# Routes of each adapter written to its 16 rows by eight transfers inside SBUF, in place of a product with a constant matrix

## The chip, the cores and the metric

The kernel runs on one core of one Trainium2 chip. The metric is device time in microseconds (us) of one execution; lower is better. A core has a matrix engine (TensorE, PE in the rows), a vector engine (VectorE, DVE), a scalar engine (ScalarE, ACT), GpSimd (POOL) and SyncE (SP), which here only issues transfers. They run their own instruction streams and meet at semaphores. SBUF is the working memory of 128 partitions; PSUM holds what the matrix engine writes, in 8 banks.

## What is computed

Eight batches of 256 tokens by 512 features. A cross attention with 16 heads and 4 key heads is added to x under a gate; then this adapter layer, under a second gate:

```python
def _L0_ffn_ref(x, A, B, W, bias):        # A (64, 16, 512), B (64, 512, 16)
    TOPK = 4
    vecs = jnp.einsum('arh,bsh->bsar', A, x)
    arrows = jnp.linalg.norm(vecs, axis=-1)
    _, idx = jax.lax.top_k(arrows, TOPK)
    routes = jax.nn.one_hot(idx, arrows.shape[-1], dtype=x.dtype).sum(-2) / TOPK
    v = jnp.einsum('bsa,bsar->bsr', routes, vecs)
    delta = jnp.einsum('bsa,ajr,bsr->bsj', routes, B, v)
    base = jnp.einsum('bsh,jh->bsj', x, W) + bias
    return base + delta
```

For each token the 4 of 64 adapters with the longest 16-vector are picked. The routes are 0 or 1 (the division by 4 sits in a constant); they mask the vectors, and later they mask the sum of the picked vectors on its way to the product with B.

## The kernel before

The work is a pipeline over batches, written out by hand for each engine. Step i does the attention of batch i (called A in the code), the adapter layer of batch i-1 (F, with f = i-1) and the query and key preparation of batch i+1 (N). Steps 1 to 5 are a loop with the same body; steps 0, 6, 7 and 8 are written apart, step 7 without N, step 8 with the adapter layer alone. Eight steps, 1 to 8, hold the adapter layer. The order on an engine is the order in which `step` writes it, so an instruction that waits holds back everything behind it on that engine.

Four names matter. `vecs` is [128, 8, 256]: the 64 adapters times 16 ranks on 8 chunks of 128 partitions, by 256 tokens. `chosen` is the mask by token, made by VectorE in `route` (L890); the matrix engine transposes it (`mask_transposed`, L511) and ScalarE copies it out of PSUM as `chosenT` (L738), bf16, with the row of adapter 8j+a of chunk j at partition 32 (j // 2) + 8 (j % 2) + a. `spread` is [128, 8, 256] in bf16: each row of `chosenT` repeated on the 16 partitions of its adapter. Before the change `spread` is made by eight products with the 0/1 matrix `expand` (`mask_spread`, L519, two in one bank) and four copies on ScalarE (L749).

Who uses `spread`: `choose` on VectorE multiplies it into `vecs` (four instructions, L900), then adds up the chunks (L905, L907, L909), and ScalarE may then overwrite `vecs` with the queries of the next batch (L768). Behind `choose`, VectorE has the sums and quotients of the attention (L919 to L937), the low parts of the queries (L959), the two products of `spread` with the sum (L947), the residual and its statistics (L975 to L988), the low part of the next `yT` (L1082) and the result (L994). The matrix engine takes from these the projection (`project`, L416), the products with B (`delta_high`, `delta_low`, L416) and, in the next step, `adapter_vecs` with `yT_hi` and `yT_lo` (L416).

Six PSUM banks go round in the order of the list `UNITS`; `bank_of` gives unit k of the list the bank k mod 6, and `take` on the matrix engine waits until the unit that held the bank has been read. Through this `adapter_vecs(2)` waits for the maxima of score unit 7, which VectorE takes (L869). SyncE issues, in this order in a step: `values`, `x_res`, two rows of shifts after `minus_ready` (L368), the next x and context (L331, L333), 24 transfers inside SBUF that stack queries and keys (L225, L230), two stores.

## Time and profile before

| what | value |
|---|---|
| median of 3 runs | 487.39 us (486.79 to 487.55) |
| the profiled execution, its own time | 487.68 us |
| its span in the trace | 485.9 us |
| TensorE busy | 436.7 us (90%), 2678 products |
| VectorE busy | 388.2 us (80%) |
| ScalarE busy | 153.1 us (32%) |
| GpSimd busy | 132.1 us (27%) |
| first score product of steps 2, 3, 4, 5, 6 | 131.53, 184.66, 237.68, 290.67, 343.67 us |
| granted TensorE clock | 0.989 of full speed over the span |

Differences between executions are read against the median; terms taken from the trace belong to the profiled execution, which is 0.3 us over the median and 1.8 us longer than its span. The loop steps are alike: 53.0 us each. The examples below are from the step that begins at 184 us (step 3). The busy share of TensorE is not a sign that it is the bound: what counts is which wait ends last at each place.

### The profile page before, as it was taken

To read this page: it belongs to the slowest core of one execution; us is meant where nothing else is said; L and a number is where in the kernel's file an instruction comes from. 1 tells how busy PE (TensorE), PEld (TensorE's weight loads), DVE (VectorE), ACT (ScalarE), POOL (GpSimd) and SP (SyncE) were. 2 spreads that over 40 slices of the span, in tenths; PEclk is the share of its full clock that TensorE was granted. 3 is DMA by queue.
4 is the path that set the end of the run, shared out by engine and by line. 5 is a ranking of instruction groups with operands and counts; after the bars stand their busy time and mean duration, and the time that the engine had idled before them with its cause. 6 is when DMAs were issued, how large, how long until landed. Compare 5 with 4: busy or idle time off the path is not lost.

```text
span 485.9 us, 8506 instructions
## 1 busy us (share of the span) xinstructions
PE 436.7 (90%) x2678; PEld 332.2 (68%) x2678; DVE 388.2 (80%) x1129; ACT 153.1 (32%) x295; POOL 132.1 (27%) x128
## 2 busy tenths in 40 slices
PE   0246877999999999999999999999999999999997
PEld 0134247856796588848896679758885799568875
DVE  5979988869896989879996989698987974596062
ACT  0453531371026401370127202550227112710320
POOL 3474653050222223051404032222205111502100
PEclk9999897999999999999999999999999999999999
DMA  6875263011521053103511152105400351000001
GB/s 208 313 163 194 98 152 81 31 57 42 141 78 55 0 132 127 40 16 81 135 43 55 38 130 91 55 0 120 136 7 1 77 141 45 2 2 37 8 1 43
DMA packets 23445, 38.59 MB, mean 79 GB/s; under 512 B 4672, under 2 KB 11968, under 8 KB 23424
## 3 DMA queue, kind: packets, MB, share of 16 engines
q1 hardware_dynamic: 21888, 33.74, 25.2%
q10 hardware_dynamic: 1152, 4.19, 2.3%
q0 software_dynamic: 384, 0.39, 0.4%
q8 instruction: 11, 0.18, 0.2%
q14 instruction: 10, 0.08, 0.1%
HBM read 18.25 MB, written 4.19 MB: 46 GB/s over the span
## 4 chain that ended last, share of the span: by engine, by line
PE 48%; issue 20%; DVE 15%; POOL 8%; ACT 6%; DMA 2%; PEldq 0%; SPq 0%; PEld 0%; POOLq 0%; DVEq 0%; ACTq 0%
PE bank L416 21%; PE acc L416 13%; PE bank L442 6%; POOL probs L1130 4%; ACT probs L697 4%; POOL r_rms L1139 3%; PE bank L536 2%; PE bank L467 2%; DVE stats L801 2%; ACT spread L749 1%; DMA vecs<-in_kw 1%; PE bank L503 1%; DVE yT_lo L1082 1%; DVE roped L841 1%; DVE x_out L994 1%
## 5 line engine op out<-in xcount | busy, mean ns | idle before, releaser
L1130 POOL TENSOR_SCALAR_AFFINE_SELECT probs<-probs 128x512 f32<-128x512 f32 x64 | 53.2, 862 | 126.0 <-ACT probs L697 125.9
L869 DVE CUSTOM_DVE_ANT_0 probs<-bank,const 128x128 f32<-128x128 f32 (+1 forms) x256 | 74.1, 351 | 9.5 <-PE bank L442 8.1
L697 ACT ACTIVATE probs<-bank 128x512 f32<-128x512 f32 x96 | 50.9, 675 | 25.3 <-PE bank L503 25.3
L721 ACT ACTIVATE probs<-bank 128x512 f32<-128x512 f32 x32 | 19.1, 598 | 109.4 <-PE bank L416 109.4
L442 PE MATMUL bank<-k_stack,q_stack 96*128 96x256 f32 x256 | 42.6, 310 | 10.4 <-PEq L438 6.7
L1139 POOL TENSOR_TENSOR r_rms<-r_rms,minus_half 128x1 f32<-128x1 f32 x16 | 21.5, 1345 | 108.4 <-DVE r_rms L983 108.4
L442 PEld LDWEIGHTS bank<-k_stack,q_stack 96*128 96x128 f32 x256 | 36.9, 210 | 15.1 <-PEq L438 7.6
L416 PE MATMUL bank<-yT_hi,w_a_hi 128*128 128x256 f32 x256 | 41.6, 285 | 0.0
L416 PE MATMUL bank<-yT_hi,w_a_lo 128*128 128x256 f32 x256 | 41.1, 283 | 0.0
L416 PE MATMUL bank<-yT_lo,w_a_hi 128*128 128x256 f32 x256 | 41.0, 283 | 0.0
L787 ACT CAST yT_hi<-bank 128x512 fp32r<-128x512 f32 x16 | 9.4, 587 | 97.0 <-PE bank L427 97.0
L503 PE MATMUL bank<-q_stack,k_stack 97*128 97x512 f32 x96 | 36.3, 470 | 3.3 <-DMA q_stack<-minus_max 2.8
L900 DVE TENSOR_TENSOR vecs<-vecs,spread 128x512 f32<-128x512 f32 x32 | 20.0, 685 | 23.4 <-ACT spread L749 23.4
L416 PEld LDWEIGHTS bank<-yT_hi,w_a_hi 128*128 128x128 f32 x256 | 35.4, 191 | 0.7 <-DVE maxima L869 0.4
L416 PEld LDWEIGHTS bank<-yT_lo,w_a_hi 128*128 128x128 f32 x256 | 35.2, 191 | 0.0
L416 PEld LDWEIGHTS bank<-yT_hi,w_a_lo 128*128 128x128 f32 x256 | 35.2, 191 | 0.0
L416 PE MATMUL acc<-w_b_hi,u_hi 128*128 128x512 f32 x128 | 34.3, 390 | 0.1
L416 PE MATMUL acc<-w_b_lo,u_hi 128*128 128x512 f32 x128 | 34.3, 389 | 0.0
L416 PE MATMUL acc<-w_b_hi,u_lo 128*128 128x512 f32 x128 | 33.3, 402 | 0.0
L1121 POOL TENSOR_TENSOR x_out<-x_res,gated_bias 128x1024 f32<-128x1024 f32 x8 | 20.4, 2548 | 36.2 <-DMA out<-x_out 19.6
L503 PEld LDWEIGHTS bank<-q_stack,k_stack 97*128 97x128 f32 x96 | 18.2, 205 | 16.0 <-ACT spread L749 8.0
L416 PEld LDWEIGHTS acc<-w_b_hi,u_hi 128*128 128x128 f32 x128 | 23.9, 188 | 5.5 <-DVE u_hi L947 0.5
(129 smaller groups left out, 837.7 us busy)
## 6 DMA issues: line engine op xcount, KB each, us to landing
q_stack<-vecs SPq DMA_DIRECT2D x96, 128.0 KB, 2.4
x_next<-in_x SPq DMA_DIRECT2D x8, 512.0 KB, 3.6
x_res<-in_x SPq DMA_DIRECT2D x8, 512.0 KB, 3.5
out<-x_out SPq DMA_DIRECT2D x16, 256.0 KB, 2.0
k_stack<-roped SPq DMA_DIRECT2D x84, 32.0 KB, 1.9
probs<-in_weights ACTq DMA_DIRECT2D x3, 512.0 KB, 8.6
ctx_next<-in_ctx SPq DMA_DIRECT2D x8, 128.0 KB, 3.4
in_yT<-in_weights ACTq DMA_DIRECT2D x2, 512.0 KB, 6.7
```

The lines of the kernel that those rows point to most:

```text
L416: ins = nc.tensor.matmul(out, l, r, start=(first and k == 0), stop=(last and k == len(terms) - 1), skip_group_check=True)
L442: ins = nc.tensor.matmul(ps[:, k * SEQ:(k + 1) * SEQ], q_stack[0:SHIFT_ROW, h, t * P:(t + 1) * P], k_stack[0:SHIFT_ROW, h // GROUP, :], st ...
L467: ins = nc.tensor.matmul(ps[q * HD:(q + 1) * HD, 0:SEQ], pick[:, parity * HD:(parity + 1) * HD], squares[:, 2 * q + parity, :], start=(par ...
L503: nc.tensor.matmul(ps[:, :], k_stack[0:SHIFT_ROW + 1, g, kb * P:(kb + 1) * P], q_stack[0:SHIFT_ROW + 1, g * GROUP:(g + 1) * GROUP, t * P:( ...
L536: ins = nc.tensor.matmul(ps[g * HD:(g + 1) * HD, :], l, pr, start=(kb == 0), stop=(kb == t), skip_group_check=True)
L697: nc.scalar.activation(to, bank("st", u)[:, :], ACT.Exp).then_inc(S["exp_done"], 1)
L721: nc.scalar.activation(squares[:, 2 * v:2 * v + 2, :], ps, ACT.Square).then_inc(S["squared"], 1)
L869: dve.tensor_tensor_reduce(slot, ps[:, k * SEQ:k * SEQ + keys], mask[:, 2 * P - keys:2 * P], 1.0, LOWEST, ALU.add, ALU.max, maxima[:, t * ...
L900: dve.tensor_tensor(part, part, spread[:, 2 * v:2 * v + 2, :], ALU.mult).then_inc(S["picked"], 1)
L1121: pool.tensor_tensor(x_out[:, :, :], x_res[:, :, :], gated_bias[:, :].unsqueeze(1).broadcast_to([P, TILES, DIM]), ALU.add).then_inc(S["bia ...
L1130: pool.affine_select(out=block_, in_=block_, compare_op=ALU.is_ge, fill=0.0, base=0, pattern=[[0, GROUP], [1, P]], channel_multiplier=-1). ...
L1139: pool.tensor_tensor(r_rms[:, t:t + 1], r_rms[:, t:t + 1], minus_half[:, 0:1], ALU.pow).then_inc(S["y_rooted"], 1)
```

## The change

`expand`, its load and its conversion, the four units `spread` of the bank order, the eight products and the four copies are gone. In their place, `spread_routes` issues eight transfers from `chosenT` to `spread`, one for each chunk: the source has 8 partitions, each read 16 times (256 bf16 values, 512 bytes), the destination 128 partitions. Four are issued by SyncE, after the two shift transfers and ahead of the load of the next x, and four by ScalarE, directly behind the copy to `chosenT`. `choose` waits for the first four before its first multiplication and for the second four before its third.

```diff
-    u += [("F", "spread", v) for v in range(4)] + [("A", "st", n) for n in range(6, 12)]
+    u += [("A", "st", n) for n in range(6, 12)]
...
+        def spread_routes(eng, f, js, name):
+
+            wait(eng, "chosenT_ready", f)
+            for j in js:
+                row = HD * (j // 2) + (j % 2) * PER_CHUNK
+                eng.dma_start(spread[:, j, :], chosenT[row:row + PER_CHUNK, :].unsqueeze(1).broadcast_to(
+                    [PER_CHUNK, RANK, SEQ])).then_inc(S[name], 16)
...
@@ block.sync @@
-                    sp.dma_start(expand_f, a["const"][:, slice(*CONST_COLS["expand"])]
-                                 ).then_inc(S["expand_loaded"], 16)
...
+                if "F" in here:
+                    spread_routes(sp, i - 1, range(0, 4), "spread_low")
                 if "X" in here and "F" in here:
                     wait(sp, "k_roped", i + 1)
                     load_x(i + 2)
...
@@ block.tensor @@
-                    for v in range(4):
-                        mask_spread(v)
...
@@ block.scalar @@
                     nc.scalar.copy(chosenT[:, :], bank("maskT", 0)[:, :].bitcast(BF16)[:, 0:SEQ]
                                    ).then_inc(S["chosenT_ready"], 1)
+                    spread_routes(act, f, range(4, 8), "spread_high")
...
-                if "F" in here:
-                    for v in range(4):
-                        wait(act, "spread_done", f, v + 1)
-                        nc.scalar.copy(spread[:, 2 * v:2 * v + 2, :],
-                                       bank("spread", v)[:, :].rearrange("p (k t) -> p k t", k=2)
-                                       ).then_inc(S["spread_ready"], 1)
...
@@ block.vector @@
             def choose(f, add):
+                wait(dve, "vecs_ready", f)
                 for v in range(4):
-                    wait(dve, "spread_ready", f, v + 1)
-                    if v == 0:
-                        wait(dve, "vecs_ready", f)
+                    if v % 2 == 0:
+                        wait(dve, ("spread_low", "spread_high")[v // 2], f)
```

What stands in a row on ScalarE in the loop, from the copy to `chosenT` on (L697 and, after the change, L690 are the exponentials; the line numbers of the two kernels differ). Before:

```order
L738 COPY chosenT<-bank 128x256 [waits maskT_done]
L211 REGISTER_ALU
L697 ACTIVATE probs<-bank 128x512 [waits st_done]
L211 REGISTER_ALU
L697 ACTIVATE probs<-bank 128x512 [waits st_done]
L749 CAST spread<-bank 128x512 [waits spread_done] x4
```

After:

```order
L728 COPY chosenT<-bank 128x256 [waits maskT_done]
L236 DMA spread<-chosenT 128x1x256 [waits chosenT_ready]
L236 DMA spread<-chosenT 128x1x256 x3
L209 REGISTER_ALU
L690 ACTIVATE probs<-bank 128x512 [waits st_done]
L209 REGISTER_ALU
L690 ACTIVATE probs<-bank 128x512 [waits st_done]
```

The four copies stood behind two exponentials; the four issues stand ahead of them.

On VectorE in the loop, from the mask on. Before:

```order
L890 TENSOR_SCALAR chosen<-replaced 128x8x16 [waits route_step]
L211 ISA
L211 REGISTER_ALU [waits spread_ready]
L900 TENSOR_TENSOR vecs<-vecs,spread 128x512 [waits vecs_ready]
L211 REGISTER_ALU
L900 TENSOR_TENSOR vecs<-vecs,spread 128x512 [waits spread_ready]
L211 REGISTER_ALU
L900 TENSOR_TENSOR vecs<-vecs,spread 128x512 [waits spread_ready] x2
L905 TENSOR_TENSOR vecs<-vecs 128x1024 [waits picked]
```

After:

```order
L875 TENSOR_SCALAR chosen<-replaced 128x8x16 [waits route_step]
L209 ISA
L209 ISA [waits vecs_ready]
L885 TENSOR_TENSOR vecs<-vecs,spread 128x512 [waits spread_low]
L885 TENSOR_TENSOR vecs<-vecs,spread 128x512
L885 TENSOR_TENSOR vecs<-vecs,spread 128x512 [waits spread_high]
L885 TENSOR_TENSOR vecs<-vecs,spread 128x512
L890 TENSOR_TENSOR vecs<-vecs 128x1024 [waits picked]
```

Each multiplication waited for one copy; now the first waits for four transfers and the third for the other four.

On the matrix engine at the start of a loop step, the score products and the first product of `adapter_vecs(0)`. Before:

```order
L442 MATMUL bank<-k_stack,q_stack 128x256 [waits yT_lo_ready]
L442 MATMUL bank<-k_stack,q_stack 128x256
L211 REGISTER_ALU
L442 MATMUL bank<-k_stack,q_stack 128x256 [waits yT_lo_ready]
L442 MATMUL bank<-k_stack,q_stack 128x256
L442 MATMUL bank<-k_stack,q_stack 128x256 [waits x1_ready]
L442 MATMUL bank<-k_stack,q_stack 128x256
L442 MATMUL bank<-k_stack,q_stack 128x256 [waits x1_ready]
```

After:

```order
L447 MATMUL bank<-k_stack,q_stack 128x256 [waits quotient_ready]
L447 MATMUL bank<-k_stack,q_stack 128x256
L209 REGISTER_ALU
L447 MATMUL bank<-k_stack,q_stack 128x256 [waits quotient_ready]
L447 MATMUL bank<-k_stack,q_stack 128x256
L447 MATMUL bank<-k_stack,q_stack 128x256 [waits yT_lo_ready]
L447 MATMUL bank<-k_stack,q_stack 128x256
L447 MATMUL bank<-k_stack,q_stack 128x256 [waits yT_lo_ready]
```

With four units fewer the banks fall otherwise from step to step: the waits for `yT_lo` move from the first two score units to the third and fourth.

## Rows read from the trace of the kernel before

**Rows 1.** Waits of VectorE, 202 to 238 us: us in total, times, longest

```profile
DVE vecs L900 <- ACT spread L749: 3.0, 1, 3.0
DVE scratch L988 <- POOL r_rms L1139: 0.9, 2, 0.4
DVE norms L877 <- PE bank L477: 0.7, 1, 0.7
```

**Rows 2.** Timeline, VectorE, step 3: start us, us, what, [idle before]

```profile
205.94 0.23 DVE L890 TENSOR_SCALAR chosen<-replaced 128x128 bf16<-128x128 f32 x1
...
209.21 2.50 DVE L900 TENSOR_TENSOR vecs<-vecs,spread 128x512 f32<-128x512 f32 x4 [3.04 <-ACT spread L749]
211.74 1.54 DVE L905 TENSOR_TENSOR vecs<-vecs 128x1024 f32<-128x1024 f32 x1
213.31 1.00 DVE L907 TENSOR_TENSOR vecs<-vecs 128x512 f32<-128x512 f32 x1
```

**Rows 3.** Timeline, VectorE, after the maxima of score unit 7

```profile
192.96 0.68 DVE L839 TENSOR_TENSOR roped<-scratch,q_cos 128x512 f32<-128x512 f32 x1
```

**Rows 4.** Timeline, TensorE: start of step 3 and of `adapter_vecs(2)`

```profile
184.06 1.58 PE L442 MATMUL bank<-k_stack,q_stack 96*128 96x256 f32 x8 [0.44 <-DVE yT_lo L1082]
...
193.09 0.75 PE L416 MATMUL bank<-yT_hi,w_a_hi 128*128 128x256 f32 x4
```

**Rows 5.** Timeline, ScalarE, around the copy to `chosenT`, step 3

```profile
207.22 0.40 ACT L738 COPY chosenT<-bank 128x256 bf16<-128x256 bf16 x1
...
208.43 2.12 ACT L749 CAST spread<-bank 128x512 bf16<-128x512 f32 x4
210.33 3.18 ACT L697 ACTIVATE probs<-bank 128x512 f32<-128x512 f32 x6
```

**Rows 6.** Timeline, TensorE: the eight products, and the attention that follows

```profile
207.83 1.05 PE L519 MATMUL bank<-chosenT,expand 128*128 128x256 bf16 x8
...
215.05 1.92 PE L536 MATMUL bank<-probs,ones 128*32 128x512 f32 x16
```

**Rows 7.** Timeline, GpSimd: the last three masks of step 3

```profile
211.19 3.62 POOL L1130 TENSOR_SCALAR_AFFINE_SELECT probs<-probs 128x512 f32<-128x512 f32 x3 [2.17 <-ACT probs L697]
```

**Rows 8.** DMA issues: queue, count, KB each, us from issue to landing

```profile
q_stack<-vecs SPq DMA_DIRECT2D x96, 128.0 KB, 2.4
...
k_stack<-roped SPq DMA_DIRECT2D x84, 32.0 KB, 1.9
...
q_stack<-minus_max SPq DMA_DIRECT2D x16, 8.0 KB, 1.8
```

**Rows 9.** Timeline, SyncE's queue: start us, us for three issues

```profile
223.93 1.86 SPq L230 DMA_DIRECT2D k_stack<-roped  x3
```

**Rows 10.** Windows: busy by engine (PE, PEld, DVE, ACT, POOL), clock, DMA share, GB/s

```profile
75.00:80.00 5.00, 4.03 (x19) 3.73 (x18) 3.60 (x17) 0.59 (x1) 0.63 (x1) 0.50 0.51 125
...
202.50:203.50 1.00, 1.00 (x6) 0.78 (x5) 0.96 (x4) 0.00 (x0) 0.00 (x0) 1.00 0.07 17
224.00:225.00 1.00, 1.00 (x6) 0.84 (x5) 1.00 (x2) 0.00 (x0) 0.00 (x0) 1.00 1.00 225
222.00:237.00 15.00, 14.63 (x69) 11.77 (x67) 13.60 (x31) 1.17 (x2) 3.94 (x3) 1.00 0.55 127
```

**Rows 11.** Timeline, steps 6 and 7: second `o_hi`, and its product

```profile
379.93 0.62 ACT L701 CAST o_hi<-scratch 128x512 fp32r<-128x512 f32 x1 [1.12 <-DVE scratch L932]
...
381.01 1.07 PE L416 MATMUL bank<-w_o_hi,o_hi 128*128 128x512 f32 x4
...
431.58 0.62 ACT L701 CAST o_hi<-scratch 128x512 fp32r<-128x512 f32 x1 [1.22 <-DVE scratch L932]
...
432.53 1.07 PE L416 MATMUL bank<-w_o_hi,o_hi 128*128 128x512 f32 x4
```

**Rows 12.** Timeline, step 8: copy to `chosenT`, first multiplication

```profile
463.74 0.37 ACT L738 COPY chosenT<-bank 128x256 bf16<-128x256 bf16 x1 [2.75 <-PE bank L511]
...
465.21 2.50 DVE L900 TENSOR_TENSOR vecs<-vecs,spread 128x512 f32<-128x512 f32 x4 [2.02 <-ACT spread L749]
```

More of the change, by code:

```diff
@@ L103, in build @@
             "p (j t) -> p j t", j=ROUTES)
-        expand_f = probs1[:, :, :, :].rearrange("p g k c -> p (g k c)")[:, 0:ROUTES * P]
         w_shape = {"o": (CHUNKS, DIM), "a": (CHUNKS, ADAPTERS * RANK), "w": (CHUNKS, DIM), "b": (ROUTES, DIM)}
@@ L126, in build @@
         ident_bf = sb("ident_bf", [P], BF16)
-        expand = sb("expand", [ROUTES, P], BF16)
         ones = sb("ones", [HD])
@@ L194, in build @@
             yT_done=2, scores_done=16, vecs_done=4, ssq_done=1, maxT_done=1, normT_done=1, st_done=12,
-            maskT_done=1, spread_done=4, pv_done=4, vsum_done=1, qkT_done=3, proj_done=2, acc_done=2,
+            maskT_done=1, pv_done=4, vsum_done=1, qkT_done=3, proj_done=2, acc_done=2,
             yT_hi_ready=2, vecs_ready=4, squared=4, ssqT_ready=1, minus_ready=1, exp_done=12, chosenT_ready=1,
-            spread_ready=4, o_hi_ready=2, v_hi_ready=1, q_hi_ready=2, k_hi_ready=1,
+            spread_low=64, spread_high=64, o_hi_ready=2, v_hi_ready=1, q_hi_ready=2, k_hi_ready=1,
             yT_lo_ready=2, maxed=32, norms_taken=1, routed=1, stat_step=10, q_step=8, k_step=5, q_roped=2, k_roped=1, picked=4,
@@ L204, in build @@
             biased=1, masked=8, rooted=1, y_rooted=2, u_lo_ready=2)
-        ONCE = ("const_loaded", "trig_loaded", "expand_loaded", "vectors_loaded", "gates_loaded", "w_hi_done",
-                "w_lo_by_pool", "w_lo_by_dve", *(f"w{s}_loaded" for s in range(len(stage))), "q_tables", "k_tables", "gated", "constants", "expand_ready", "fills", *(f"first_keys{g}" for g in range(KV)), "exponents")
+        ONCE = ("const_loaded", "trig_loaded", "vectors_loaded", "gates_loaded", "w_hi_done",
+                "w_lo_by_pool", "w_lo_by_dve", *(f"w{s}_loaded" for s in range(len(stage))), "q_tables", "k_tables", "gated", "constants", "fills", *(f"first_keys{g}" for g in range(KV)), "exponents")
         S = {k: sem(k) for k in (*PER, *ONCE)}
@@ L267, in build @@
                 "st": lambda n: ("exp_done", n + 1), "maskT": lambda n: ("chosenT_ready", 1),
-                "spread": lambda n: ("spread_ready", n + 1),
                 "pv": lambda n: (("sums_taken", "quotient_ready")[n % 2], n // 2 + 1),
@@ L512, in mask_transposed @@
                     ins.then_inc(S["maskT_done"], 1)
-                def mask_spread(v):
-                    if v == 0:
-                        wait(pe, "chosenT_ready", f)
-                    ps = take("spread", v)
-                    for k in range(2):
-                        ins = nc.tensor.matmul(ps[:, k * SEQ:(k + 1) * SEQ], expand[:, 2 * v + k, :], chosenT[:, :],
-                                               start=True, stop=True)
-                    ins.then_inc(S["spread_done"], 1)
                 def attend(u):
@@ L664, in step @@
                     wait_all_split(pe)
-                    pe.wait_ge(S["expand_ready"], 1)
                 if F:
```

4 lines of the change are left out of this document (removed).

## The prediction, made before the changed kernel ran

> **What bounds the kernel now.** TensorE has the largest busy share, so the first question is whether it or another engine closes the loop. I read the waits of VectorE first, from its mask to the end of step 3: it waits 3.0 us for the spread routes, twice 0.45 us for a power that GpSimd computes from its own result, and 0.7 us for the norms [rows 1]. There is nothing else: from the first multiplication at 209.21 on [rows 2] VectorE does not stand still for anybody but GpSimd's two small answers, which move with it. At the end of the step TensorE waits for VectorE (0.44 us, for the low part of `yT`) [rows 4]. In the next step TensorE seems free, but `adapter_vecs(2)` takes a bank that VectorE must have read: the maxima of score unit 7 are done at 192.96 [rows 3] and the first product starts at 193.09 [rows 4]. So the loop runs: first multiplication, all of VectorE's work to the maxima of unit 7 of the next step, then TensorE up to the norms, VectorE's selection, `chosen` (ends 206.17) [rows 2], transpose, `chosenT` on ScalarE (ends 207.62) [rows 5], spread, first multiplication. The piece from `chosenT` to the multiplication is 209.21 - 207.62 = 1.59 us, and it lies on this path with no slack.
>
> **What replaces the 1.59 us.** Call T the time from the end of `chosenT` to the first multiplication after the change. It holds four issues on SyncE, the movement, and a landing. No row shows this transfer (8 source partitions, each read 16 times, two queues at once), so both sides are bounds.
>
> The lower one: three issues on a queue take 1.86 us [rows 9], so the fourth starts 1.86 us after the first, and the smallest transfer inside SBUF lands 1.8 us after its issue [rows 8]. T is at least 0.05 + 1.86 + 1.8 = 3.7 us. It holds if the data move as fast as they are issued. It excludes a gain on this piece.
>
> The upper one: the fastest second of the transfers that stack queries, with the DMA engines fully busy, moved 225 GB/s [rows 10], with 32 source partitions in each. If the rate goes with the source partitions, two spread transfers at once (16 partitions) reach 112 GB/s. The eight carry 8 x 128 x 512 B = 524 KB, 4.7 us, and with 1.8 us for issue and landing T is 6.5 us.
>
> I take 524 KB at 127 GB/s, the mean over the 15 us in which SyncE stacks queries and keys [rows 10], which is 4.1 us, and T = 1.8 + 4.1 = 5.9. It is the only row of many small transfers inside SBUF in a row, and it is nearer to the upper end since that side shares its kind of source.
>
> The rate of packets can be read too. The two shift transfers are 32 rows of 512 B and took 0.07 of 16 engines for 1 us [rows 10], 35 ns each; 1024 packets on 16 engines are then 2.2 us, less than the issue, and T would be near the lower end. The Trainium skill ("DMA: Bandwidth & Descriptors", section "Why a DMA increments its semaphore by 16 and not by 1") says that a transfer runs on the largest number of engines, up to 16, that divides the slowest dimension of both sides; here 8 and 128, so 8 engines. By that rule the 35 ns packets would need 128 x 35 = 4.5 us and T would be 6.3, not 3.7 to 4.2. No row of before has a side of 8, so the trace can't tell; the sum does not use it.
>
> **The sum.** In a loop step the first multiplication comes 5.9 - 1.6 = 4.3 us later. One thing comes back: today the additions behind it run beside GpSimd's masks [rows 7] and take 1.54 and 1.00 us, where two multiplications of 512 elements take 1.25 [rows 2] and a product of 512 takes 0.68 [rows 3]: the overlap costs 0.3 us in each, 0.6 in all. Moved by 4 us, the additions leave the masks behind, and the multiplications meet the last of them; I count half, 0.3 us. So 4.0 us for each of the five loop steps: 20.0 us.
>
> In steps 6 and 7 TensorE, not VectorE, closes the step. The second `o_hi` ends at 380.55 and 432.20, and TensorE takes it at 381.01 and 432.53 [rows 11]: the first 0.46 and 0.33 us are free. That leaves 3.6 and 3.7 us. In step 8 nothing lies beside it: from `chosenT` (ends 464.11) to the multiplication 1.10 us [rows 12], so 5.9 - 1.1 = 4.8 us.
>
> 20.0 + 3.6 + 3.7 + 4.8 = 32.1 us.
>
> **What I cost at nothing.** The eight products (1.05 us in a row) [rows 6] leave TensorE, which then waits for ScalarE or VectorE. The attention behind them starts at 215.05 [rows 6], held by GpSimd's masks (end 214.81) [rows 7] and these by the exponentials. On ScalarE four issues at 0.62 us, 2.5 us, stand ahead of the exponentials where 2.1 us of copies stood between them [rows 5, 9]: the exponentials, and the attention, come about 0.4 us later. Cover: VectorE needs this attention some 2 us after its additions, and is 4 us late itself; without that cover it would be 0.4 us a step. At the start of a step the moved banks let TensorE begin its scores without waiting for `yT_lo`, 0.44 us of wait [rows 4] and two units of scores, 0.7 us in all; but `adapter_vecs(2)` still stands behind unit 7's maxima, so it is lost. On SyncE the load of the next x goes some 6 us later; VectorE reads it with the statistics near the end of the step, behind all of `choose` and the residual. If the transfers of ScalarE had to share engines with this load, its four would land later than SyncE's; the two multiplications between the waits (1.25 us) cover part. The start of the kernel loses one load of 512 KB and one conversion; I see no wait that they end and count 0, within 1 us.
>
> From the profiled execution, 487.7 + 32.1 = 519.8; it stands 0.3 over the median, so 519.5 us.
>
> **The rivals.**
>
> Issue is the limit (T = 3.7). For it: the packet rate of 35 ns [rows 10]. Against it: 8 source partitions. The loop steps cost 3.7 - 1.6 - 0.3 = 1.8, steps 6 and 7 1.4 and 1.5, step 8 2.6: 14.5 us, 501.9 us.
>
> The queues are slower than either bound. If the transfers went one after the other, each from 8 partitions at 225 x 8 / 32 = 56 GB/s, 524 KB would take 9.4 us and T would be 11.2. That is 5.3 us more in each of eight steps, 42 us, 562 us. For it: each source row is read 16 times. Against it: two queues, with different source partitions. T = 7.5, a milder form, is 532.
>
> TensorE's clock. TensorE would stand idle for some 3 us in a row ahead of the projection in each step. After the thin stretch before the first loop step it ran at half clock, 1.2 GHz, over 5 us [rows 10]. If that came in every loop step, some 2.5 us of products would be lost, of which 1 to 1.5 us is slack against VectorE: about 1.3 us in seven steps, 529 us.
>
> Faster: TensorE is the bound after all, and the landing is hidden. The eight products would save their 1.05 us in eight steps: 479 us. It decides if T stays under 1.6 + 0.3 us, or if something else holds VectorE for 4 us anyway. Against it stand the landing of 1.8 us alone and the empty list of VectorE's waits [rows 1].
>
> **How the numbers follow.** Forecast (T from 4.8 to 7) 55%; issue as the limit, T from 3.7 to 4.8, 22%; the clock on top 8%; queues slower than T = 7.5 11%; faster 3%; no change 1%. The range reaches from the issue limit to T = 7.5, 501 to 533 us, and leaves out some 15%. Two tenths of a per cent, 1 us, is about what a measurement of this kernel tells from no change. Slower holds 96%, faster 3%.
>
> **What would show it.** The wait of VectorE ahead of its first multiplication grows from 3.0 to about 7.3 us in steps 1 to 7 and its releaser is a transfer into `spread`. The transfers land 1.8 us after the issue for the first, 4 us or more for the last; if all land within 2 us of their issue, the issue is the limit. The start of each loop step is 57 us after the last, not 53.0. TensorE waits for `o_hi` or the sum, some 3 us. It is wrong if VectorE's other waits grow, if the granted clock in the loop leaves 1.00, or if the second pair of multiplications waits again.

## The result

| | before | after |
|---|---|---|
| median of four runs | 487.38 us (486.79 to 487.55) | 530.09 us (529.76 to 530.95) |
| the profiled execution | 487.68 us | 530.28 us |
| its span | 485.9 us | 528.5 us |
| granted TensorE clock over the span | 0.989 | 0.961 |

The changed kernel is slower: the ratio of the times is 1.088, with an interval of 1.086 to 1.090. The prediction was 519.5 us with a range of 501 to 533. The change costs 42.7 us where I had worked out 32.1.

The waits of VectorE in step 3 of the kernel after, in the stretch that answers to [rows 1] (us in total, times, longest):

```profile
DVE vecs L885 <- DMA spread<-chosenT: 8.5, 1, 8.5
DVE scratch L973 <- POOL r_rms L1124: 0.9, 2, 0.4
DVE norms L862 <- PE bank L482: 0.7, 1, 0.7
```

Only one line has changed. The wait of 3.0 us for ScalarE's copy is now one of 8.5 us for a transfer; the other two are what they were. VectorE's timeline of that step after (start us, us, what, idle before it), the answer to [rows 2]:

```profile
215.06 0.23 DVE L875 TENSOR_SCALAR chosen<-replaced 128x128 bf16<-128x128 f32 x1
223.84 2.93 DVE L885 TENSOR_TENSOR vecs<-vecs,spread 128x512 f32<-128x512 f32 x4 [8.55 <-DMA spread<-chosenT]
226.81 1.23 DVE L890 TENSOR_TENSOR vecs<-vecs 128x1024 f32<-128x1024 f32 x1
228.07 0.69 DVE L892 TENSOR_TENSOR vecs<-vecs 128x512 f32<-128x512 f32 x1
228.79 0.43 DVE L894 TENSOR_TENSOR ssqT<-vecs 128x256 f32<-128x256 f32 x1
```

The four multiplications stand in one row without idle time between them, so the second pair did not wait again. The three additions take 2.35 us where they took 3.28 before (1.54 and 1.00 [rows 2], and 0.74 for the last), and the multiplications 2.93 where they took 2.50. The last addition before:

```profile
214.35 0.74 DVE L909 TENSOR_TENSOR ssqT<-vecs 128x256 f32<-128x256 f32 x1
```

ScalarE in the same step after, the answer to [rows 5]:

```profile
216.34 0.40 ACT L728 COPY chosenT<-bank 128x256 bf16<-128x256 bf16 x1
216.77 3.60 ACTq L236 DMA_DIRECT2D spread<-chosenT  x4
220.49 4.03 ACT L690 ACTIVATE probs<-bank 128x512 f32<-128x512 f32 x8 [3.75 <-issue]
```

and the queue of SyncE:

```profile
216.76 4.38 SPq L236 DMA_DIRECT2D spread<-chosenT  x4
221.43 0.88 SPq L336 DMA_DIRECT2D x_next<-in_x  x1
```

`chosenT` ends at 216.74 and the first multiplication starts at 223.84, so T is 7.1 us, and four issues take 3.6 and 4.4 us, not 2.5. Windows of the same stretch and of step 8 (busy by engine, then clock, DMA share and GB/s, as in [rows 10]):

```profile
218.00:221.00 3.00, 0.03 (x1) 0.00 (x0) 0.00 (x0) 0.52 (x2) 0.00 (x0) 1.00 0.44 90
221.00:223.00 2.00, 1.86 (x6) 0.68 (x10) 0.00 (x0) 2.00 (x6) 1.27 (x2) 0.62 0.49 118
223.00:225.00 2.00, 2.00 (x16) 0.40 (x8) 1.16 (x2) 1.51 (x4) 1.49 (x2) 0.53 0.94 265
...
500.00:503.00 3.00, 0.00 (x0) 0.00 (x0) 0.00 (x0) 0.00 (x0) 0.00 (x0) 0.73 0.46 102
503.00:511.00 8.00, 5.29 (x13) 4.25 (x14) 2.50 (x4) 0.00 (x0) 0.00 (x0) 0.50 0.10 26
```

While the spread transfers alone are moving (218 to 221), the DMA share is 0.44 in the mean. TensorE is empty for 3 us and its clock then falls, to 0.62 and 0.53.

**Where the 42.6 us of span went.** In steps 1 to 8, T is 8.2, 7.5, 7.1, 7.1, 7.0, 7.4, 7.4 and 6.5 us after, where it was 1.6 five times, 1.5 twice and 1.1: 46.1 us more. `chosenT` of step 1 ends at 99.21, 2.3 us earlier than before (101.48). From one first multiplication to the next, steps 1 to 7 give back 4.2 us, mostly the additions. From the first multiplication of step 8 to the end the kernel needs 23.6 us where it needed 20.7, 2.9 more. 46.1 - 2.3 - 4.2 + 2.9 = 42.5.

### The profile page after: what moved, and what is told of

Its sections match the earlier page's. It is cut to its first block, busy times and chain, and to the rows that moved or that the text cites. A ratio compares the mean times of both kernels' runs of the same rounds, so it can differ in the third digit from the quotient of the medians.

```text
span 528.5 us, 8394 instructions
## 1 busy us (share of the span) xinstructions
PE 445.9 (84%) x2614; PEld 329.3 (62%) x2614; DVE 384.3 (73%) x1129; ACT 137.0 (26%) x262; POOL 120.5 (23%) x128
## 2 busy tenths in 40 slices
DMA packets 32004, 42.24 MB, mean 80 GB/s; under 512 B 5168, under 2 KB 20656, under 8 KB 31984
## 4 chain that ended last, share of the span: by engine, by line
PE 35%; issue 24%; DVE 20%; ACT 6%; POOL 4%; ACTq 4%; DMA 4%; SPq 3%; DVEq 1%; POOLq 0%
PE bank L421 16%; PE acc L421 12%; ACT probs L690 5%; ACTq L236 3%; PE bank L447 3%; POOL r_rms L1124 3%; DVE probs L854 2%; DMA spread<-chosenT 2%; SPq L236 2%; PE bank L472 2%; DVE stats L786 1%; PE bank L544 1%; DVE vecs L885 1%; DVE scratch L818 1%; SPq L223 1%
## 5 line engine op out<-in xcount | busy, mean ns | idle before, releaser
L1115 POOL TENSOR_SCALAR_AFFINE_SELECT probs<-probs 128x512 f32<-128x512 f32 x64 | 42.5, 682 | 143.8 <-ACT probs L690 143.7
L885 DVE TENSOR_TENSOR vecs<-vecs,spread 128x512 f32<-128x512 f32 x32 | 23.0, 776 | 69.5 <-DMA spread<-chosenT 69.5
L690 ACT ACTIVATE probs<-bank 128x512 f32<-128x512 f32 x96 | 48.7, 621 | 52.0 <-issue 27.0
L508 PE MATMUL bank<-q_stack,k_stack 97*128 97x512 f32 x96 | 34.3, 463 | 25.4 <-ACT probs L690 22.6
L447 PE MATMUL bank<-k_stack,q_stack 96*128 96x256 f32 x256 | 44.0, 312 | 8.0 <-PEq L443 5.7
L711 ACT ACTIVATE probs<-bank 128x512 f32<-128x512 f32 x32 | 19.1, 597 | 109.4 <-PE bank L421 109.4
L508 PEld LDWEIGHTS bank<-q_stack,k_stack 97*128 97x128 f32 x96 | 19.3, 210 | 35.7 <-ACT probs L690 27.6
L532 PE MATMUL bank<-probs,values 128*32 128x512 f32 x192 | 28.7, 704 | 5.7 <-DVE scratch L904 5.7
L532 PE MATMUL bank<-probs,ones 128*32 128x512 f32 x192 | 30.4, 741 | 0.5 <-POOL probs L1115 0.5
```

Source lines behind the costliest of these rows:

```text
L447: ins = nc.tensor.matmul(ps[:, k * SEQ:(k + 1) * SEQ], q_stack[0:SHIFT_ROW, h, t * P:(t + 1) * P], k_stack[0:SHIFT_ROW, h // GROUP, :], st ...
L508: nc.tensor.matmul(ps[:, :], k_stack[0:SHIFT_ROW + 1, g, kb * P:(kb + 1) * P], q_stack[0:SHIFT_ROW + 1, g * GROUP:(g + 1) * GROUP, t * P:( ...
L532: ins = nc.tensor.matmul(ps[g * HD:(g + 1) * HD, :], l, pr, start=(kb == 0), stop=(kb == t), skip_group_check=True)
L690: nc.scalar.activation(to, bank("st", u)[:, :], ACT.Exp).then_inc(S["exp_done"], 1)
L711: nc.scalar.activation(squares[:, 2 * v:2 * v + 2, :], ps, ACT.Square).then_inc(S["squared"], 1)
L885: dve.tensor_tensor(part, part, spread[:, 2 * v:2 * v + 2, :], ALU.mult).then_inc(S["picked"], 1)
```

## The experiments

The theory after the result: a spread transfer runs on half of the DMA engines because its source has 8 rows, and the price is that of its packets (here one row of 512 bytes each) on these engines. The rivals were the repeated or neighbouring rows of the source, the issues, the bytes, and time lost elsewhere (the clock, TensorE's work) that only looked like T. Unless it says otherwise, the edit is made to the kernel after, and T and the period of the loop steps (53.0 before, 58.0 after) are read from the profiled run; "in the loop" of T means steps 2 to 7. The five kernels with wrong routes (rows apart, no repeat, four engines, half the bytes, no transfers) ran once each, so their times have no interval.

### Sixteen source rows

```diff
-                row = HD * (j // 2) + (j % 2) * PER_CHUNK
-                eng.dma_start(spread[:, j, :], chosenT[row:row + PER_CHUNK, :].unsqueeze(1).broadcast_to(
-                    [PER_CHUNK, RANK, SEQ])).then_inc(S[name], 16)
+                row = 2 * PER_CHUNK * j
+                eng.dma_start(spread[:, j, :], chosenT[row:row + 2 * PER_CHUNK, :].unsqueeze(1).broadcast_to(
+                    [2 * PER_CHUNK, RANK // 2, SEQ])).then_inc(S[name], 16)
```

> The mask tile is filled with every adapter on two neighbouring columns, so that a transfer reads 16 rows of chosenT 8 times each instead of 8 rows 16 times. Packets, bytes and issues are as in the changed kernel; it computes the reference. Theory (the transfers run on 8 of the 16 DMA engines, and these carry 128 packets of about 41 ns each: 1.8 + 5.3 = 7.1 us from chosenT to the first multiplication): 16 engines carry 64 packets each, 2.6 us, and the time from chosenT to the first multiplication falls to 4.2 to 4.8 us, 2.6 us less in each of eight steps, and the DMA share while they run goes from 0.44 to about 0.8; time 505 to 510 us. Rival (generating 128 pieces from a repeating pattern is slow on the issuing queue): the pattern still repeats, 7.1 us stay, 530 us. Rival (source rows): also faster, so this run does not tell rows from engines.

Measured: 514.68 us (514.0 to 515.4), ratio 1.056 (1.053 to 1.058). T is 4.7 to 4.8 us in the loop, and the period 56.2. A window in which hardly anything but the transfers runs:

```profile
214.00:215.00 1.00, 0.00 (x0) 0.00 (x0) 0.00 (x0) 0.23 (x1) 0.00 (x0) 1.00 0.94 210
```

All 16 engines are busy now (0.94), at 210 GB/s in this one microsecond, where the three of 218 to 221 had 90. T came out as the theory said, but the time lies above its 505 to 510 us: of the 2.4 us that T lost, the period kept 1.8. The difference is in the row of the multiplications:

```profile
216.84 3.49 DVE L885 TENSOR_TENSOR vecs<-vecs,spread 128x512 f32<-128x512 f32 x4 [6.11 <-DMA spread<-chosenT]
```

They meet GpSimd's masks for longer, 3.49 us where they took 2.93.

### Eight rows that are not neighbours

```diff
-                eng.dma_start(spread[:, j, :], chosenT[row:row + PER_CHUNK, :].unsqueeze(1).broadcast_to(
+                eng.dma_start(spread[:, j, :], chosenT[j:P:RANK, :].unsqueeze(1).broadcast_to(
```

> Each transfer reads 8 rows of chosenT 16 times as in the changed kernel, but rows that lie 16 partitions apart instead of next to each other (so the routes are those of other adapters; the work is the same). Theory (eight engines): nothing changes, 7.1 us from chosenT to the first multiplication, 530 us. Rival (neighbouring source partitions share a way into SBUF and set the rate): with the rows spread over all partitions the time falls to about 4.5 us, 505 to 510 us.

Measured: 520.57 us; T from 5.6 to 6.3 in the loop, 5.9 in the mean. Neither theory had this. The number of engines is unchanged (the counts of packets further down show it), the rows are only moved apart, and T falls by 1.3 us (the mean after is 7.2): of the price of the 8-row transfer a part is due to neighbouring rows. It is largest while ScalarE's first transfer moves alone, which the following windows show, neighbours first, then rows apart (the last figures are clock, DMA share and GB/s):

```profile
218.20:219.20 1.00, 0.00 (x0) 0.00 (x0) 0.00 (x0) 0.00 (x0) 0.00 (x0) 1.00 0.35 42
```

```profile
216.40:217.00 0.60, 0.00 (x1) 0.00 (x0) 0.00 (x0) 0.00 (x0) 0.00 (x0) 1.00 0.43 96
```

The engines are about as busy in both and move 42 GB/s against 96: their packets last longer. SyncE's four issues shorten as well:

```profile
215.14 3.01 SPq L235 DMA_DIRECT2D spread<-chosenT  x4
```

They take 3.01 us, not 4.38.

### No row read twice

```diff
-                row = HD * (j // 2) + (j % 2) * PER_CHUNK
-                eng.dma_start(spread[:, j, :], chosenT[row:row + PER_CHUNK, :].unsqueeze(1).broadcast_to(
-                    [PER_CHUNK, RANK, SEQ])).then_inc(S[name], 16)
+                eng.dma_start(spread[:, j, :], chosenT[:, :]).then_inc(S[name], 16)
```

> Each transfer copies all 128 rows of chosenT once into spread (the routes are wrong; packets of 512 B, bytes and issues are as in the changed kernel). Theory (eight engines, 41 ns a packet): 16 engines, 64 packets each, 4.2 to 4.8 us from chosenT to the first multiplication, as with the sixteen rows: 505 to 510 us. Rival (source rows): clearly faster than with sixteen rows, 3.7 us, the limit of the issue. Rival (the repeating pattern is slow to issue): the issues fall from 0.6 to 1.4 us each to 0.6 us, also 3.7 us.

Measured: 513.16 us, T 4.1 to 4.2 in the loop, period 56.0. T lies at the edge of what the theory said, the time above its 505 to 510 us. The page of the profile gives a landing for these transfers:

```profile
spread<-chosenT SPq DMA_DIRECT2D x32, 64.0 KB, 2.1
spread<-chosenT ACTq DMA_DIRECT2D x32, 64.0 KB, 2.0
```

Against the sixteen rows only 0.6 us go, so what their repetition and neighbourhood cost is small beside the 2.4 us of the number of engines. The 0.6 us is a least value: three issues (1.8 us) and the landing (2.1) already make 3.9 us, so here the issue is the limit and faster packets would not show.

### Four engines

```diff
-                row = HD * (j // 2) + (j % 2) * PER_CHUNK
-                eng.dma_start(spread[:, j, :], chosenT[row:row + PER_CHUNK, :].unsqueeze(1).broadcast_to(
-                    [PER_CHUNK, RANK, SEQ])).then_inc(S[name], 16)
+                eng.dma_start(spread[0:124, j, :], chosenT[0:124, :]).then_inc(S[name], 16)
```

> As the run without repeats, but each transfer copies 124 rows of chosenT instead of 128 (the last four partitions of spread keep a constant written once; the routes are wrong). 124 divides by 4 and by no larger number up to 16. Theory (the number of engines is the largest divisor): 4 engines with 248 packets each, 10.2 us, 12 us from chosenT to the first multiplication, some 5 us more than the changed kernel in each step: 570 us. Rival (source rows or pattern, engines always 16): as the run without repeats, 500 to 510 us.

Measured: 545.03 us, T mostly 9.0 to 9.3 in the loop. The window before the next load of x is issued:

```profile
222.00:224.00 2.00, 0.46 (x3) 0.04 (x1) 0.00 (x0) 0.01 (x1) 0.00 (x0) 1.00 0.20 51
```

The share is 0.20, which fits 4 of 16 engines. The counts of small packets fit it exactly. The pages of the profile, of the run without transfers (further down), the kernel after, the sixteen rows and this run:

```profile
DMA packets 23299, 38.04 MB, mean 80 GB/s; under 512 B 4656, under 2 KB 11952, under 8 KB 23280
DMA packets 32004, 42.24 MB, mean 80 GB/s; under 512 B 5168, under 2 KB 20656, under 8 KB 31984
DMA packets 32517, 42.26 MB, mean 82 GB/s; under 512 B 5680, under 2 KB 21168, under 8 KB 32496
DMA packets 31492, 42.11 MB, mean 78 GB/s; under 512 B 4912, under 2 KB 20144, under 8 KB 31472
```

The 64 spread transfers add 512, 1024 and 256 packets under 512 B: 8, 16 and 4 for each. The run with rows apart has 5168 too, so 8; the one without repeats 5680, so 16.

The direction of the theory was right, the size not: less data than with 128 rows, no repetition, and T is 5 us longer, 9.2 where I had expected 12. The 248 packets of an engine cost (9.2 - 1.8) / 248 = 30 ns each, if 1.8 us [rows 8] are for issue and landing. The same sum gives (5.9 - 1.8) / 128 = 32 ns for the eight rows apart and (7.1 - 1.8) / 128 = 41 ns for the eight neighbours. My 12 us had carried the 41 ns of the neighbours over to rows that have none of it.

### Half the bytes

```diff
-                eng.dma_start(spread[:, j, :], chosenT[row:row + PER_CHUNK, :].unsqueeze(1).broadcast_to(
-                    [PER_CHUNK, RANK, SEQ])).then_inc(S[name], 16)
+                eng.dma_start(spread[:, j, 0:P], chosenT[row:row + PER_CHUNK, 0:P].unsqueeze(1).broadcast_to(
+                    [PER_CHUNK, RANK, P])).then_inc(S[name], 16)
```

> Transfers as in the changed kernel (8 source rows, each 16 times) but of the first 128 tokens only: as many packets, 256 B each instead of 512 (the other half of spread keeps a constant, the routes of its tokens are wrong). So far T, from the end of chosenT to the first multiplication, is 7.2 us with 8 neighbouring rows, 5.9 with 8 rows apart, 4.2 with 128 rows. Theory (a packet costs some 30 ns of its engine whatever it carries, and neighbouring rows add bytes through a narrow way into SBUF, 10 ns a packet): half the bytes take away half or all of the 10 ns but little of the 30: T 5.5 to 6.2. Rival (all is bytes): 1.8 + 5.4 / 2 = 4.5 us.

Measured: 517.35 us, T 5.2 to 5.4 in the loop, below the 5.5 to 6.2 of the theory and above the 4.5 of the rival. By the same sum a packet of 256 B costs 27 ns where one of 512 B cost 41. Halving the bytes took a third off, so a packet does not cost some 30 ns whatever it carries, and it is not all bytes either. On a straight line through the two sizes, which two points don't prove, 13 ns would go with the packet and 28 with its 512 B.

### No transfers

```diff
-                if "F" in here:
-                    spread_routes(sp, i - 1, range(0, 4), "spread_low")
...
-                    spread_routes(act, f, range(4, 8), "spread_high")
...
-                    if v % 2 == 0:
-                        wait(dve, ("spread_low", "spread_high")[v // 2], f)
```

> The changed kernel without the eight transfers and without the waits for them; spread holds a constant written once in step 0 (routes wrong; every other instruction as in the changed kernel). The first multiplication may start right behind chosen, 1.45 us before chosenT ends. Theory (the piece from chosen to the first multiplication lies wholly on the path): each loop step is 3.0 us shorter than before until TensorE or ScalarE closes the step, 50 to 51.5 us for 53.0, and the time is 462 to 475 us. Rival (something else in the changed kernel costs part of the 43 us): well over 475.

Measured: 477.03 us, period 51.7. This removes the transfers, the waits, and the dependence on `chosenT`: the multiplications start 1.5 us before `chosenT` ends, 3.1 us earlier than before. Yet a step is shorter by only 1.3 us:

```profile
202.14 4.24 DVE L880 TENSOR_TENSOR vecs<-vecs,spread 128x512 f32<-128x512 f32 x4
...
206.41 1.54 DVE L885 TENSOR_TENSOR vecs<-vecs 128x1024 f32<-128x1024 f32 x1
```

The four multiplications lie wholly beside GpSimd's masks and take 4.24 us, 1.74 more than the 2.50 of before; 3.1 - 1.7 = 1.4. The time lies just above the range that I had expected, for this reason. With no transfers VectorE's only waits from its mask to the end of the step are again those for GpSimd's power (0.9 us) and the norms (0.7 us), so it is still the bound. It also gives a balance for the kernel after and two of the runs above. The period moves by the change of T, plus that of the four multiplications (2.50 before), minus 0.9 where the additions are clear of the masks. After: 5.5 + 0.4 - 0.9 = 5.0, measured 5.0. Sixteen rows: 3.2 + 1.0 - 0.9 = 3.3, measured 3.2. No repeat: 2.6 + 1.3 - 0.9 = 3.0, measured 3.0. No other term is needed in the loop.

### One queue

```diff
                     spread_routes(sp, i - 1, range(0, 4), "spread_low")
+                    spread_routes(sp, i - 1, range(4, 8), "spread_high")
...
-                    spread_routes(act, f, range(4, 8), "spread_high")
```

> The changed kernel with all eight transfers issued by SyncE and none by ScalarE. Theory (the DMA engines set the pace, not the issue): the eight share the same engines; T for the first four falls, since they no longer share with the other four, to about 1.8 + 64 x 41 ns = 4.5 us, and the second four land at 7.2 or a little later; VectorE then waits ahead of its third multiplication instead of its first. The exponentials on ScalarE come 3.6 us earlier. Third multiplication at about 7.5 us instead of 8.5 after chosenT: each step up to 1 us shorter, 522 to 530 us. Rival (issue is the limit): eight issues in a row on one queue, 8 x 0.62 us and a landing are 6.7 us at best and, with issues of up to 1.4 us, 9 to 10 us: 535 to 545 us.

Measured: 534.2 us (533.47 to 535.25), ratio 1.096 (1.093 to 1.099), between the two expectations, 4.1 us slower than two queues.

```profile
216.97 6.51 SPq L236 DMA_DIRECT2D spread<-chosenT  x8
...
222.63 1.29 DVE L885 TENSOR_TENSOR vecs<-vecs,spread 128x512 f32<-128x512 f32 x2 [7.13 <-DMA spread<-chosenT]
226.10 1.29 DVE L885 TENSOR_TENSOR vecs<-vecs,spread 128x512 f32<-128x512 f32 x2 [2.17 <-DMA spread<-chosenT]
```

The first four transfers, by themselves, let VectorE start 5.7 us after `chosenT` (216.94), the last four 9.2 us after it. With two queues the first four need 7.1 us, and the last four are there when the third multiplication wants them, at about 8.6 us. The second queue thus costs 1.4 us of the first half and gives at least 0.6 us at the second, which is the one that counts.

### TensorE kept busy in step 8

```diff
+                        for k in range(30):
+                            nc.tensor.matmul(banks[bank_of("st", 4)][:, :], w_hi["w"][:, 0, 0:P], w_hi["w"][:, 1, :],
+                                             start=True, stop=True, skip_group_check=True)
```

These thirty products have a result that nobody reads; they stand ahead of the sixteen that add up the chosen vectors in step 8.

> The changed kernel with 30 products of 128x512 into a free bank ahead of the sum of the picked vectors in step 8, where TensorE stands idle for 7.2 us (it computes the reference; the added products are thrown away). Theory (the 16 products of the sum take 6.6 us instead of 3.7 because the granted clock has fallen to 0.50 during the idle stretch): with the engine busy the clock stays, the 16 products take 3.7 us, and the kernel is about 2.9 us faster, 527.2 us. Rival (the products are slow for another reason, such as their inputs coming late): nothing gained, or slower by what of the added 6.8 us is not covered.

Measured: 528.72 us (528.1 to 529.54), ratio 1.084 (1.081 to 1.086). The sixteen products before, after, and here, in TensorE's timeline:

```profile
466.05 3.69 PE L548 MATMUL bank<-vecs,const 128*128 128x256 f32 x16 [0.84 <-DVE vecs L900]
```

```profile
505.71 6.60 PE L544 MATMUL bank<-vecs,const 128*128 128x256 f32 x16 [7.20 <-DVE vecs L885]
```

```profile
500.48 6.97 PE L541 MATMUL bank<-w_w_hi 128*128 128x512 f32 x30
507.90 3.69 PE L547 MATMUL bank<-vecs,const 128*128 128x256 f32 x16 [0.45 <-DVE vecs L888]
```

They take 3.69 us, as before the change, and the stretch from the first multiplication to the end is 20.7 us again. The 2.9 us of step 8 were the clock, which had fallen to 1.2 GHz in 7.2 us of idle time. The profile shows the whole of it, but the kernel gained only half: 528.72 us is above the 527.2 of the theory, and the medians moved by 1.4 us. In the profiled pair (529.54 against 530.28) this run lost 2.6 us in step 1, where `chosenT` ends 1.1 us later and T is 9.7 us, not 8.2. Nothing of the edit has run by then. Whether the other executions lost as much there, no row says.

### The load of the constants moved (kernel before)

```diff
-                    sp.dma_start(expand_f, a["const"][:, slice(*CONST_COLS["expand"])]
-                                 ).then_inc(S["expand_loaded"], 16)
...
                 if here == "NX":
+                    sp.dma_start(expand_f, a["const"][:, slice(*CONST_COLS["expand"])]
+                                 ).then_inc(S["expand_loaded"], 16)
```

with ScalarE's conversion of it moved behind its first splits of the weights.

> The kernel before, with the load of the constant matrix (512 KB) issued behind the first stacks of queries instead of among the first loads, and its conversion on ScalarE behind those of the first weights; all else as before, and it computes the reference. In the changed kernel the copy to chosenT of step 1 ends 2.3 us earlier than before although nothing of the change has run yet but the removal of this load and conversion. Theory (the load among the first ones delays the loads behind and beside it): 2 to 2.3 us less, 485.1 to 485.4 us, and the wait of VectorE for the key weights falls from 1.9 to 0.8 us. Rival (the difference comes from code or bank order): no change.

Measured: 487.24 us, ratio 0.999 (0.998 to 1.000), and `chosenT` of step 1 ends at 101.45, as before. The theory falls: the place of the load does not explain the 2.3 us that the changed kernel gains up to there, and the wait for the key weights fell to 1.2 us, not 0.8.

### The routes read from PSUM (kernel before)

A route to a faster kernel: the product with the constant matrix stays, and VectorE reads its result directly. ScalarE's copies, which the products of `spread` with the sum need, come after the multiplications, between the exponentials, and TensorE takes a bank again only when both have read it.

```diff
-                        wait(act, "spread_done", f, v + 1)
+                        if v and "A" in here:
+                            exponentials(5 + v)
+                        wait(act, "picked", f, v + 1)
...
-                    wait(dve, "spread_ready", f, v + 1)
+                    wait(dve, "spread_done", f, v + 1)
...
-                    dve.tensor_tensor(part, part, spread[:, 2 * v:2 * v + 2, :], ALU.mult).then_inc(S["picked"], 1)
+                    dve.tensor_tensor(part, part, bank("spread", v)[:, :].rearrange("p (k t) -> p k t", k=2),
+                                      ALU.mult).then_inc(S["picked"], 1)
```

> The kernel before, but the four multiplications read the routes from PSUM as soon as the products are done, and ScalarE's copies to SBUF, which only the later products with the sum need, come behind them, each between two exponentials; it computes the reference. Before, the first multiplication starts 0.78 us after the first copy begins. Theory (the piece from chosenT to the first multiplication lies on the path with no slack): it starts at about 0.65 us after chosenT instead of 1.59, 0.9 us less a step; the run without transfers gave back 1.3 of 3.1 us, so at most as much of it is seen as is not taken by the overlap with GpSimd's masks: 0.4 to 0.9 us in eight steps, 480 to 484 us. Rival (exponentials delayed by the copies' waits hold the masks and the attention of the second tile, which then closes the step): no gain or slower, 487 to 490 us.

Measured: 510.2 us (504.31 to 512.18), ratio 1.043 (1.038 to 1.048). T is 0.73 us (I had said 0.65), and still the profiled execution (508.62 us) is 21 us slower than that of before, and the ratio lies above both expectations. VectorE's waits over the whole kernel:

```profile
DVE scratch L924 <- PE bank L538: 23.3, 14, 2.2
...
DVE vecs L904 <- PE bank L521: 16.7, 8, 2.2
```

and TensorE's:

```profile
PE bank L505 <- ACT spread L753: 11.8, 28, 0.5
```

The direction is the rival's, the size larger than I had said. The four banks of the routes are the ones that the next scores take. 28 times TensorE wants them before they are free, the attention is late, and VectorE waits 23.3 us for it. Less the 6.6 us that T saves in eight steps, this is 17 of the 21 us; the rest was not separated (the granted clock over the span was 0.960, not 0.989). The same with the late load was 506.51 us (503.62 to 511.82), ratio 1.037 (1.035 to 1.039), nowhere near the gains that I had added up:

> The late load and the multiplications from PSUM together; it computes the reference. The two act in different places (start, every step), so the gains add: 478 to 482 us. Rival: one of them gave nothing, then this is as the other.

### Half of the routes read from PSUM (kernel before)

```diff
-                    for v in range(4):
-                        wait(act, "spread_done", f, v + 1)
+                    for v in (2, 3, 0, 1):
+                        wait(act, *(("picked", f, v + 1) if v < 2 else ("spread_done", f, v + 1)))
...
-                    wait(dve, "spread_ready", f, v + 1)
+                    if v < 2:
+                        wait(dve, "spread_done", f, v + 1)
+                    else:
+                        wait(dve, "spread_ready", f, v - 1)
...
+                    by = (spread[:, 2 * v:2 * v + 2, :] if v > 1 else
+                          bank("spread", v)[:, :].rearrange("p (k t) -> p k t", k=2))
```

> The kernel before, with the routes made by the matrix product as there. Its first two multiplications of VectorE read their routes from PSUM as soon as the products are done, the last two read the copies in SBUF; ScalarE's four copies stay where they stood, in the order third, fourth, first, second, and the first two wait for the multiplications that read the same banks. Theory: the first multiplication no longer waits for a copy (it starts 0.7 us after the end of chosenT, as in the version that read all four from PSUM, in place of 1.6), TensorE's scores and ScalarE's exponentials keep their times to within 0.3 us a step, so 0.4 to 0.8 us a step go: 481 to 484 us. Rival: the two banks come free some 0.6 to 1 us later, TensorE's sixth and seventh scores and with them exponentials, masks and attention move by as much, and the step is no shorter or longer: 487 to 492 us.

Measured: 485.86 us (485.17 to 486.78) against 487.56 in the same call, ratio 0.9966 (0.9956 to 0.9977). It is the only version that beats the kernel before, by 1.7 us, which lies between the theory (481 to 484 us) and the rival (487 to 492). VectorE's waits in step 3, as in [rows 1]:

```profile
DVE vecs L907 <- PE bank L521: 2.2, 1, 2.2
DVE scratch L995 <- POOL r_rms L1147: 0.9, 2, 0.4
DVE scratch L926 <- PE bank L538: 0.9, 1, 0.9
DVE norms L879 <- PE bank L479: 0.7, 1, 0.7
```

The wait for the routes falls from 3.0 to 2.2, and a new one of 0.9 us appears, for the attention; TensorE waits 1.0 us for a copy ahead of its scores, which it did not before. The period is 52.8 us: 0.2 us are kept of the 0.87 us by which T fell (1.60 to 0.73).

## Why the prediction was right, and where it was wrong

**The bound and the path** (right). VectorE's one large wait was the 1.6 us piece, and the change put a transfer in its place that nothing covers. The other waits of VectorE in step 3 are unchanged, the balance above closes with T and VectorE's own rows, and without transfers the kernel is at 477 us.

**T** (the term that was mis-sized). I took 5.9 us and held 6.5 for the upper bound. Measured were 7.0 to 7.5 us in steps 2 to 7, 8.2 in step 1 and 6.5 in step 8. In the sum that is 46.1 us for T where my terms hold 34.9: 11.2 us too little, more than the whole miss. The mean rate of the stacking transfers, 127 GB/s [rows 10], was no rate for this shape. It is a mean over 15 us in which the engines were busy for 0.55 of the time, with larger packets, while here the first packet starts 1.3 us after `chosenT` and the last ends 6.7 us after it (packet records of step 3): 524 KB in 5.4 us, 97 GB/s. The upper bound was no bound either, since it took the rate to go with the number of source partitions and gave 112 GB/s. What sets the rate of these 512 B packets is the number of engines and a price for each packet, which grows when the source rows are neighbours. The packet price of 35 ns was already in [rows 10]. On half of the engines it gives 128 x 35 = 4.5 us and T = 6.3, as the prediction worked out and left unused, and the price of the neighbours, 1.3 us by the run with the rows apart, is more than what is then missing.

The shares of 0.94, 0.44 and 0.20, for sources of 16, 8 and 124 rows, are what the rule makes of them that the Trainium skill gives in "DMA: Bandwidth & Descriptors", section "Why a DMA increments its semaphore by 16 and not by 1": a transfer takes the largest number of engines, up to 16, that divides the slowest dimension of both sides. By that rule they would be 1.00, 0.50 and 0.25, and the traces agree.

**The issues** (a price that I had as a constant). I counted 0.62 us for one [rows 9]. On the two queues they took 0.85 and 0.89 us in the middle, up to 1.42 and 1.49:

```profile
L236 SPq DMA_DIRECT2D spread<-chosenT x32: 615/850/1423, 99.2 to 500.7; - x32
L236 ACTq DMA_DIRECT2D spread<-chosenT x32: 612/886/1493, 99.2 to 501.9; - x32
```

With 3.6 us of issues ahead of them, the last of ScalarE's exponentials ends 7.8 us after `chosenT` (5.9 before [rows 5]), 1.9 later where I had said 0.4. It cost nothing in step 3: the attention for it was there when VectorE came out of its additions at 229.2. That cover held because VectorE itself was 5 us late.

**What comes back** (right in kind). I counted 0.3 us a step. The additions gave 0.9 and the multiplications took 0.4, so 0.5. I had both effects, with 0.6 for the additions and half of it lost to the multiplications.

**Steps 6 and 7** (right in the sum). I had 0.7 and 0.6 us come back there. T grows by 5.9 us in step 7 and by 5.4 in step 8, and the distances between the first multiplications, 6 to 7 and 7 to 8, by 5.05 and 4.72: 0.8 and 0.7 come back. What was far off in these terms is T alone. Some 0.5 of each is the balance of the additions, as in the loop, so the free time of TensorE was worth 0.3 and 0.2 us, less than the 0.46 and 0.33 that I had read.

**Step 8** (one term missing). 4.8 us were for T, and it grew by 5.4. The clock in step 8 is not in the sum: another 2.9 us, shown by the run that keeps TensorE busy.

**The clock in the loop** (a rival that half came). It did fall, to 0.62 and 0.53 for 4 us in step 3, as the rival said, and by my own list that was a sign of being wrong. The price of 1.3 us a step did not come: the balance closes without it, since VectorE is what is waited for. No run kept the clock up in the loop, so this rests on the balance alone. What I had not seen is that it would cost where TensorE is the only engine at work, in the last step.

**The start** (costed at nothing, and it was not). `chosenT` of step 1 comes 2.3 us earlier. The traces give a part of it. TensorE's products ahead of the first scores of step 1 start at 72.96, 1.4 us earlier than before (74.38), and the scores behind them no longer stand still for `yT_lo`. Before and after:

```profile
76.89 1.65 PE L442 MATMUL bank<-k_stack,q_stack 96*128 96x256 f32 x6 [0.97 <-DVE yT_lo L1082]
```

```profile
73.73 2.55 PE L447 MATMUL bank<-k_stack,q_stack 96*128 96x256 f32 x8
```

The wait is gone because the banks have moved, so `adapter_vecs(0)` starts 2.3 us earlier, at 76.08 for 78.34. How much of that lasts depends on the execution. In the run with the thirty products, the same code up to there, it starts at 76.48, but the granted clock from 77 to 80 is 0.50 where it was 0.82 after, and `chosenT` ends at 100.27. In the eight other kernels without the matrix `chosenT` of step 1 ends between 99.34 and 100.74, so 0.7 to 2.1 us earlier than before, and the 2.3 us are the most that any execution shows. The run with the load moved had `adapter_vecs(0)` 0.7 us early as well (77.66) and had lost that by `adapter_vecs(2)` (83.24, before 83.27). Where the first 1.4 us come from, the load, the conversion or the execution, was not separated and stays open.

**The forecast as a case** (T from 4.8 to 7) was just missed, T lying above 7 in seven of eight steps and the milder form of the slow queues (T = 7.5, 532 us) being the nearest: it had the time to 2 us, with another cause, since it let the transfers go one behind the other at 56 GB/s each. Here eight of sixteen engines take 5.4 us for all eight. That 530 us lies inside the range is partly luck: the top of the range was set by that other cause, and of the terms beside T, what comes back (1.4 us more than I had) and the start (2.3) nearly cancel the clock of step 8 (2.9).

## What to carry to other kernels

A transfer inside SBUF whose side is 8 rows ran on half of the DMA engines. In these runs the time of the eight transfers, less 1.8 us for issue and landing, was packets of 512 B per engine times 30 to 46 ns (46 by the sum for sixteen rows, (4.75 - 1.8) / 64; without repeats the issue is the limit), not bytes by a rate read from larger packets; look for the number of engines first. Eight products (1.05 us) and a first copy were 1.6 us of path, and no form of the eight 64 KB transfers tried here took under 3.9 from `chosenT` to the multiplication, so such a replacement belongs off the path or nowhere. And when a piece of the path is shortened, what lies just behind it decides what is kept: of 3.1 us 1.3, of 0.87 us 0.2.

## What the runs showed that I had not expected

Neighbouring source rows cost about 10 ns a packet: T falls from 7.2 to 5.9 us in the mean when the eight rows are moved sixteen partitions apart, with the same number of engines, packets and bytes. Why neighbours cost this no run shows. And four issues on SyncE took 4.38 us with neighbouring rows and 3.01 with rows apart, which fits a slow transfer holding up the issue of the next one; no run tests that by itself. Step 1 had the longest T in every version with transfers but one: 8.2 us where the loop has 7.1, 4.9 where it has 4.2, 6.8 where it has 5.9, 5.7 where it has 5.2.

VectorE read its second operand from PSUM as fast as from SBUF: two multiplications took 1.28 us from the bank and 1.29 from `spread`.

```profile
208.06 1.28 DVE L907 TENSOR_TENSOR vecs<-vecs,bank 128x512 f32<-128x512 f32 x2 [2.18 <-PE bank L521]
209.26 1.29 DVE L907 TENSOR_TENSOR vecs<-vecs,spread 128x512 f32<-128x512 f32 x2
```

A multiplication of 512 elements takes 0.63 us alone and 1.06 beside GpSimd's masks (4.24 for four).
